# A graph-attention and feed-forward layer: the second feed-forward matmul with plain 32-bit operands

### What does this kernel compute?

```python
h = layernorm(x)
q, k, v = h @ Wq, h @ Wk, h @ Wv
e = einsum('ehd,ehd->eh', k[src], q[dst]) / 8
a = segment_sum(softmax_over_dst(e) * v[src], dst)
x1 = layernorm(h + a @ Wo, ln1_g, ln1_b)
f = relu(x1 @ W1 + b1) @ W2 + b2          # <- W1 is 512x32, W2 is 32x512
x = x + layernorm(x1 + f, ln2_g, ln2_b)
# then a feed-forward layer quantised to 8 bits, 512 -> 32 -> 512
x = x + bitlinear(round_clamp(relu(bitlinear(layernorm(x), w_up))), w_down)
```

### What does the change do?

The inner values and W2 stay plain 32-bit numbers. The first matmul uses the 32 columns of W1 as they are, one ReLU writes 32 rows, `hidden_low` is gone, and the second matmul has 33 rows: 32 inner values and a row of ones for b2. The setup makes no copies of W1 and no low parts of W2 and b2. Semaphores are renumbered to match.

```diff
-        w1_sb, w1g, wd_raw = sb([P, KC, FF]), sb([P, KC, 3, FF]), sb([P, KC, FF])
+        w1_sb, wd_raw = sb([P, KC, FF]), sb([P, KC, FF])
-        w2e = sb([3 * FF + 2, D], F32R)
+        w2e = sb([FF + 1, D])
-        hTe = two([3 * FF + 2, ROWS], F32R)
-        hfull = sb([2 * FF, ROWS])
+        hTe = two([FF + 1, ROWS])
...
-            for c in range(3):
-                sp.dma_start(b1_col[c * FF:(c + 1) * FF, :], b1.rearrange("(p k) -> p k", k=1)).then_inc(w_in, 16)
-                sp.dma_start(w2f[c * FF:(c + 1) * FF, :], W2[:, :]).then_inc(w_in, 16)
-            sp.dma_start(w2f[3 * FF:, :], row(b2)).then_inc(w_in, 16)
+            sp.dma_start(b1_col[:], b1.rearrange("(p k) -> p k", k=1)).then_inc(w_in, 16)
+            sp.dma_start(w2e[0:FF, :], W2[:, :]).then_inc(w_in, 16)
+            sp.dma_start(w2e[FF:, :], row(b2)).then_inc(w_in, 16)
...
-            sp.wait_ge(set_v, 10)
-            sp.dma_start(w2e[3 * FF + 1:, :].bitcast(F32), w2lo[3 * FF:3 * FF + 1, :]).then_inc(blo_in, 16)
...
-            def hidden_low(q, par):
-                u = num(q, par)
-                dve.wait_ge(hT_s, 2 * u + 2)
-                V.tensor_tensor(hTe[par][FF:2 * FF, :], hfull[FF:, :], hTe[par][FF:2 * FF, :].bitcast(F32),
-                                ALU.subtract).then_inc(hlo_s, 1)
...
-                run(1, hidden_low)
...
-                for k in range(KC):
-                    V.tensor_copy(w1g[:, k, :, :], w1_sb[:, k, :].unsqueeze(1).broadcast_to([P, 3, FF])).then_inc(set_v, 1)
-                V.tensor_copy(w2e[0:3 * FF + 1, :], w2f).then_inc(set_v, 1)
-                dve.wait_ge(set_v, 9)
-                V.tensor_tensor(w2lo[0:3 * FF + 1, :], w2f, w2e[0:3 * FF + 1, :].bitcast(F32),
-                                ALU.subtract).then_inc(set_v, 1)
-                dve.wait_ge(set_v, 10)
-                V.tensor_copy(w2e[2 * FF:3 * FF, :], w2lo[2 * FF:3 * FF, :])
...
-                at_least(act, hlo_s, u)
-                A.activation(hTe[par][0:3 * FF, :], SMZ[0:3 * FF, 0:ROWS], ACT.Relu, bias=b1_col[:]).then_inc(hT_s, 1)
-                A.activation(hfull[FF:, :], SMZ[FF:2 * FF, 0:ROWS], ACT.Relu, bias=b1_col[FF:2 * FF]).then_inc(hT_s, 1)
+                A.activation(hTe[par][0:FF, :], SMZ[0:FF, 0:ROWS], ACT.Relu, bias=b1_col[:]).then_inc(hT_s, 1)
...
             def weights_done():
                 pe.wait_ge(set_a, 1)
-                pe.wait_ge(blo_in, 16)
...
-                    last = T.matmul(SMZ[0:3 * FF, 0:ROWS], w1g[:, k, :, :].rearrange("p c f -> p (c f)"), uT[:, k, :],
+                    last = T.matmul(SMZ[0:FF, 0:ROWS], w1_sb[:, k, :], uT[:, k, :],
...
             def ffn(q, par):
-                pe.wait_ge(hlo_s, num(q, par) + 1)
+                pe.wait_ge(hT_s, num(q, par) + 1)
                 for j in range(2):
                     T.matmul(FB[j][:], hTe[par][:, j * P:(j + 1) * P], w2e[:], start=False, stop=True,
                              skip_group_check=True).then_inc(f_s, 1)
```

### Where does the old version spend its time?

One profiled execution on the slowest core, in us unless ns is written; L12 is line 12 of the kernel. 1 busy time (PEld: TensorE's weight loads), 2 busy tenths in 40 slices (PEclk: granted clock), 3 DMA queues, 4 the chain that ended last, 5 costly groups with the idle time before them and its releaser, 6 DMA issues.

```text
span 718.7 us, 11850 instructions
## 1 busy us (share of the span) xinstructions
PE 602.2 (84%) x3238; PEld 434.3 (60%) x3238; DVE 611.5 (85%) x1619; ACT 435.0 (61%) x803; POOL 515.6 (72%) x645
## 2 busy tenths in 40 slices
PE   2599999998898989899889899888469999999520
PEld 1487776776676767668668667666245555555410
DVE  5635899798898998998998999998979999999861
ACT  0226595675775875875856766867456576675630
POOL 7256768778788787787787788687666777777632
PEclk9999998998998998998989999999779999999765
DMA  3722222132132132132232232125123323332101
GB/s 110 223 67 74 73 71 78 59 105 73 59 104 73 60 103 74 58 103 73 73 107 76 87 112 73 58 66 170 60 73 118 132 96 119 117 122 83 60 30 52
DMA packets 27048, 63.33 MB, mean 88 GB/s; under 512 B 6589, under 2 KB 11845, under 8 KB 26958
## 3 DMA queue, kind: packets, MB, share of 16 engines
q0 software_dynamic: 16640, 51.96, 22.5%
q1 hardware_dynamic: 10358, 10.84, 4.8%
HBM read 37.02 MB, written 21.01 MB: 81 GB/s over the span
## 4 chain that ended last, share of the span: by engine, by line
PE 37%; DVE 26%; issue 18%; ACT 9%; POOL 7%; DVEq 1%; DMA 0%; ACTq 0%; POOLq 0%
PE bank L1098 20%; PE bank L1021 4%; DVE sb L386 4%; DVE sb L439 3%; PE bank L1003 3%; DVE sb L376 3%; ACT sb L651 2%; DVE sb L352 2%; DVE sb L362 2%; PE bank L1129 2%; PE bank L1041 2%; PE bank L1116 1%; ACT sb L706 1%; ACT sb L644 1%; PE bank L1030 1%
## 5 line engine op out<-in xcount | busy, mean ns | idle before, releaser
L1098 PE MATMUL bank<-sb 128*128 128x256 f32 x640 | 156.6, 402 | 0.7 <-ACT sb L711 0.7
L1098 PEld LDWEIGHTS bank<-sb 128*128 128x128 f32 x640 | 126.4, 202 | 20.4 <-ACT sb L711 1.1
L847 POOL DMA_INDIRECT sb<-in_x_dram,sb x80 | 88.5, 1106 | 28.4 <-issue 28.0
L856 POOL DMA_INDIRECT out_dram<-sb x80 | 83.4, 1042 | 32.4 <-issue 27.3
L817 POOL TENSOR_TENSOR sb<-sb 128x1024 f32<-128x1024 f32 x40 | 94.3, 2357 | 9.5 <-DVE sb L376 9.5
L644 ACT ACTIVATE sb<-sb 128x512 int16<-128x512 f32 x80 | 60.7, 806 | 66.4 <-POOL sb L833 66.4
L666 ACT ACTIVATE sb<-bank,sb 128x256 f32<-128x256 f32 x160 | 76.9, 561 | 21.1 <-PE bank L1003 20.7
L1021 PE MATMUL bank<-sb 128*96 128x256 f32 x320 | 84.8, 411 | 0.7 <-issue 0.7
L822 POOL TENSOR_TENSOR sb<-sb 128x6 f32<-128x6 f32 x41 | 57.0, 1391 | 39.1 <-DVE sb L407 38.7
L1116 PE MATMUL bank<-sb 128*128 128x256 f32 x320 | 73.9, 384 | 0.0
L1138 PE MATMUL bank<-sb 128*128 128x512 f32 x160 | 73.1, 600 | 0.0
(11 more groups left out here) (188 smaller groups left out, 1212.4 us busy)
## 6 DMA issues: line engine op xcount, KB each, us to landing
sb<-sb SPq DMA_DIRECT2D x10, 512.0 KB, 3.3
sb<-in_x_dram,sb POOLq DMA_INDIRECT x120, 3.5
out_dram<-sb POOLq DMA_INDIRECT x80, 3.0
sb<-in_L_gnn_Wk_dram SPq DMA_DIRECT2D x1, 1024.0 KB, 5.4
sb<-in_L_gnn_Wq_dram SPq DMA_DIRECT2D x1, 1024.0 KB, 5.5
sb<-in_L_gnn_Wv_dram SPq DMA_DIRECT2D x1, 1024.0 KB, 5.4
sb<-in_L_gnn_Wo_dram SPq DMA_DIRECT2D x1, 1024.0 KB, 8.2
sb<-in_dst_dram SPq DMA_DIRECT2D x1, 390.6 KB
```

The lines of the kernel that those rows point to most:

```text
L847: G.indirect_dma_start(xin[par][:, j, :], None, x[:, :], bass.IndirectOffsetOnAxis(ap=rows_i[:, 2 * u + j:2 * u + j + 1], axis=0)).then_in ...
L856: G.indirect_dma_start(out[:, :], bass.IndirectOffsetOnAxis(ap=sct_i[:, 2 * u + j:2 * u + j + 1], axis=0), res[par][:, j, :], None, bounds ...
L1098: last = T.matmul(EB[m % 2][:, side * ROWS:(side + 1) * ROWS], w[:, k, m * P:(m + 1) * P], hT[:, side, k, :], start=(k == 0), stop=(k == K ...
```

### How long did it take before?

| | |
|---|---|
| median time | 715.39 us |
| profiled execution | 720.47 us, span 718.7 us |
| TensorE busy | 602.2 us (84%) |
| TensorE weight loads | 434.3 us (60%) |
| VectorE busy | 611.5 us (85%) |
| ScalarE busy | 435.0 us (61%) |
| GpSimd busy | 515.6 us (72%) |
| chain that ended last | PE 37%, DVE 26%, issue 18%, ACT 9%, POOL 7% |

### What was expected?

TensorE and VectorE were both taken as near their limit in the woven stretch, with VectorE leading in the last ten steps. 715.4 + 15 (woven stretch) - 4 (last steps) - 2 (setup) = 724 us, range 708 to 741.

### Faster or slower?

The kernel now needs 1.1% more time.

The changed kernel takes 725.76 us (median of 4 runs, 725.50 to 726.01) against 715.62 us (715.02 to 717.27) beside it: ratio 1.0111, 95% interval 1.0078 to 1.0145. The profiled execution of the kernel before, 720.47 us, was one of its longer ones, so the two traces differ by 5.2 us (spans 718.7 and 723.9 us) where the medians differ by 10. Of the kernel before there is no trace of a shorter execution, so it isn't known where its extra 5 us lie.

The account below looks back on a forecast made before the run.

Parts of the forecast that it names:

- The savings: Removed per unit: 0.52 us of VectorE and 0.47 us of ScalarE; about 0.4 us a step shows in the last ten.
- The price of the longer matmul: Second matmul on TensorE: 0.91 us against 0.39 us a tile, so 0.52 us more, 1.04 us a unit, 42 us in all.
- The woven stretch, forecast +15 us: Edge work beside node units, 120 to 420 us: half the added 1.04 us hides; 0.5 us over 30 steps, +15 us.
- The last stretch, forecast -4 us: Last ten steps: VectorE leads, TensorE has 1.7 us of room a step, savings show at about 0.4 us each, -4 us.
- The first matmul, taken as unchanged: First matmul on TensorE: still streams 256 columns, so its time was taken as unchanged.
- The setup, forecast -2 us: Setup: seven vector instructions and five transfers removed, taken as 2 us saved.

### Why the total was right, and where the reasons were not

**The main cause.** The second matmul with plain 32-bit operands costs TensorE 1.25 us more a unit, and its 33 rows, instead of 98, another 0.35 us a unit. In the last ten steps both are paid in full, +15.1 us, and the work taken from VectorE and ScalarE gives nothing back there. Before these steps that work and a higher clock cancel the cost. Kernels that lie between the two show the terms. With only the types changed the kernel takes 737.8 us, 19.6 us above the 718.2 us measured beside it (ratio 1.0298, interval 1.0248 to 1.0349). With the low part, the second ReLU and the threefold columns of W1 removed as well, but 98 rows kept, it takes 717.8 us, so 20.0 us come back (ratio 1.0012, 0.9983 to 1.0040). With 33 rows, which is the change, it is 725.8 us, 8.0 us more (ratio 1.0111; 7 us by the ratios). The savings thus pay for the type, and the loss that is left is about the price of the 33 rows.

**The total.** 724 us was forecast, with a range of 708 to 741, and 725.8 us came out: slower, as forecast. The number was right by luck: of the two stretches behind the sum, the one put at +15 us came out at -4.6 us and the one put at -4 us at +15.1 us. The trace of the kernel before is of an execution 5 us above its median, so the -4.6 may be as little as nothing; it is far from +15 either way.

**The price of the longer matmul.** 0.52 us a tile, 1.04 us a unit, was taken from busy time (0.39 us for the rounded form against 0.91 us). It measured 1.25 us a unit between the starts of neighbouring instructions, and a step of the last stretch with the types alone changed is 1.23 us longer (14.18 against 12.95 us). This term was too small. The busy time of a rounded matmul that comes in a pair holds the modelled end of the pair, 0.71 us for the two, while the next group starts 0.56 us after the first. The long form, four instructions to a unit, starts the next group 1.72 us after the first, 0.43 us for each, and the group ahead of it takes 0.91 instead of 0.82 us. The Trainium skill, "FP8 and Floating Point Precision", section "TensorE Precision Notes", states four passes for true FP32. By an estimate from that, four passes of 512 columns at 2.4 GHz are 0.85 us a tile; the trace agrees, with 1.72 us for two tiles.

**The woven stretch, forecast +15 us.** The added work was to hide by half in TensorE's idle time, taken as 1.2 us a step (24.3 us over 19 steps are 1.28 us). With the types alone changed, the 26 steps took 432.2 us against 429.7 (+2.4), so nearly nothing of it showed, and in the changed kernel they took 425.2 (-4.6). Three things were missing. First, TensorE's waits there hang on the other two engines: the one for VectorE's `stage_D` fell from 11.8 to 4.0 us as soon as the matmul got longer, and to 1.8 us with the savings. Second, the second ReLU stood ahead of the eviction that TensorE waits for, 10.3 us before and 6.6 without it. Third, the clock: the kernel before fell to 1.2 GHz once in about three steps, at a price of 3.3 us (two steps of the same kind of 19.5 and 16.2 us), and its mean there was 0.93 against 0.99 after. Three steps with the clock up in both kernels take 47.91 us before and 48.76 after, so without the drops the change costs time there too; in the 15 steps in which the clock fell six times before and never after, the changed kernel is 11.8 us shorter. The changed kernel with rounded operands, so with the savings and the old short matmul, takes 417.9 us for the 26 steps, 12 us less than before, at a clock still at 0.95.

**What holds the clock up stays open.** Useless 32-bit matmuls added to the old kernel brought it to 764.7 us in all units and to 745.5 us in the woven stretch alone, with a clock of 0.95 between 120 and 480 us. With the types alone changed, which also only adds work to TensorE, the clock was 0.98, and 0.99 with the savings too. Neither TensorE's busy time nor its waits order these runs: with the useless matmuls in all units it was busy 347.17 of 360 us and waited 12.8 us for other engines, with the types changed 342.16 and 17.8 us.

**The last stretch, forecast -4 us.** VectorE was said to lead and TensorE to have 1.7 us of room a step, from 112.69 of 130 us. That window reached into the drain of the pipeline. In its full steps, TensorE and VectorE of the kernel before are busy alike, 95.96 and 96.27 us:

```profile
560.00:660.00 100.00, 95.96 (x481) 55.21 (x480) 96.27 (x264) 69.17 (x127) 75.48 (x91) 1.00 0.34 114
```

4.04 us in 7.7 steps are 0.5 us of room, most of it the 0.44 to 0.52 us in which TensorE waits for ScalarE's `evict_q2T`. The longer matmul doesn't fill this room: the changed kernel waits for the same eviction as long, 3.3 us in this window in both. The steps went from 12.95 to 14.57 us (+15.1 us over ten, of which the first has 1.0 us), and around the second matmul the chain through the changed kernel stays on TensorE:

```profile
588.57 0.19 PE bank L965 x8
588.76 0.92 PE bank L1018 x8
589.69 1.91 PE bank L1024 x4
591.60 1.02 PE bank L980 x8
592.62 3.44 PE bank L1115 x8
```

The savings were worth nothing there, where 0.4 us a step was forecast: a step with the types alone changed takes 14.18 us and one with the savings too (98 rows) 14.22 us.

**The first matmul, taken as unchanged, and the row count.** Eight 256-column instructions take 1.8 us from start to start with 96 columns of weights or with 32. That was right. But 33 rows instead of 98 in the second matmul cost 0.35 us a step in the last stretch (14.57 against 14.22 us) and 8.0 us in all, which no term of the sum had.

**The setup, forecast -2 us.** The first step began 2.7 us earlier. This term held. The two steps between the stretches and the end, which had no term, became 1.1 and 1.6 us shorter.

### What carries over to other kernels?

Price a matmul by the distance between the starts of neighbouring groups, not by its busy time or mean duration, and read an engine's room from a window of full steps only, without the drain. Where two engines are level, look stage by stage for which one starves the other, since work taken from one can be worth 13.7 us in one stage (26 steps, with plain operands and 98 rows) and nothing in the next. Fewer rows in a matmul aren't free: in a stream of 128-row matmuls compare the weight loads on both sides before rows are cut, as padding 33 rows back to 98 with zeros gave about 8 us here.

### What did the runs show of the hardware that was not expected?

- The weight loads around a 33-row matmul between 128-row ones start late. The next group follows 1.91 us after the start of the four 33-row instructions and 1.72 us after four with 98 rows; the one before lasts 1.00 instead of 0.91 us. The rounded form shows the same (0.66 against 0.56 us, and 1.01 against 0.82 us for the group before). The Trainium skill, "TensorEngine Tiling (Array Packing)", section "Key Properties", states that a change of the tiling mode drains TensorE. That 33 rows are such a mode is a guess which no run here tests; only the delay is shown.
- TensorE's clock went down in the kernel before although it was busy 275.67 of 300 us and its longest wait there was 1.9 us; it stayed at 2.4 GHz from 128 to 480 us in the changed kernel, where the longest wait for another engine was 0.9 us. With useless matmuls in all units it fell four times between 200 and 480 us, with TensorE busier and its waits fewer than in the run with the types alone changed, where it fell once in that time.
